# A three-level attention and expert block: a new order of the work, with 7 idle matrix products in place of 37

**Profile.** One profiled execution on the slowest core, in us unless ns is written; L12 is line 12 of the kernel. 1 busy time (PEld: TensorE's weight loads), 2 busy tenths in 40 slices (PEclk: granted clock), 3 DMA queues, 4 the chain that ended last, 5 costly groups with the idle time before them and its releaser, 6 DMA issues.

```text
span 333.1 us, 5605 instructions; the slowest of 8 cores (325.4 to 333.1 us)
## 1 busy us (share of the span) xinstructions
PE 307.0 (92%) x2098; PEld 217.7 (65%) x2098; DVE 197.0 (59%) x447; ACT 126.0 (38%) x236; POOL 52.6 (16%) x66
## 2 busy tenths in 40 slices
PE   7599999999899988998988996998999999999996
PEld 3487978876577557664543434564458687888884
DVE  0664174377553747689674766488485479476361
ACT  1331442232360515334544542533656036053340
POOL 1620001111000101010100167010701420404000
PEclk9897797899998999999999998999999999999999
DMA  6938868328794350583016691000000000000000
GB/s 156 308 70 180 190 130 188 71 48 177 159 192 141 67 125 0 124 183 78 2 41 152 200 221 40 2 0 3 0 1 2 1 33 0 1 33 0 32 2 31
DMA packets 21837, 28.20 MB, mean 85 GB/s; under 512 B 4157, under 2 KB 11827, under 8 KB 21811
## 3 DMA queue, kind: packets, MB, share of 16 engines
q1 hardware_dynamic: 21427, 27.75, 35.4%
q10 hardware_dynamic: 384, 0.10, 0.1%
HBM read 7.78 MB, written 1.05 MB: 27 GB/s over the span
## 4 chain that ended last, share of the span: by engine, by line
PE 77%; SPq 6%; DVE 5%; DMA 4%; ACT 4%; issue 3%; POOL 0%; DVEq 0%
PE gen L953 21%; PE st L1043 9%; PE gen L1182 7%; PE sum L1063 7%; PE o L1063 6%; SPq L484 6%; PE gen L1013 4%; PE st L953 4%; PE gen L1118 3%; PE o L1079 3%; DMA stacked<-pack 2%; PE st L1182 2%; PE st L1079 2%; DMA probs<-x 2%; PE gen L1166 2%
## 5 line engine op out<-in xcount | busy, mean ns | idle before, releaser
L659 ACT ACTIVATE probs<-st 128x512 f32<-128x512 f32 (+2 forms) x112 | 61.6, 577 | 76.8 <-PE st L1043 60.2
L759 DVE TENSOR_REDUCE mx<-gen 128x1 f32<-128x512 f32 (+3 forms) x109 | 68.6, 671 | 17.8 <-PE gen L1013 15.5
L1043 PE MATMUL st<-stacked 97*128 97x512 f32 (+3 forms) x184 | 50.6, 359 | 8.8 <-issue 4.5
L1043 PEld LDWEIGHTS st<-stacked 97*128 97x128 f32 x184 | 31.0, 201 | 26.6 <-issue 11.9
L574 POOL TENSOR_TENSOR xt_lo<-o_n,xt_hi 128x512 fp32r<-128x512 f32 (+2 forms) x12 | 14.2, 1185 | 157.4 <-DVE xt_hi L794 157.4
L1063 PE MATMUL sum<-probs,ones 128*32 128x512 f32 (+4 forms) x368 | 30.2, 443 | 0.1
L1063 PE MATMUL o<-probs,v_sb 128*32 128x512 f32 (+4 forms) x368 | 29.1, 427 | 0.5 <-ACT v_sb L637 0.5
L1013 PE MATMUL gen<-stacked 96*128 96x512 f32 (+1 forms) x80 | 24.8, 373 | 3.1 <-DMA stacked<-pack 2.7
L1182 PE MATMUL gen<-late 128*128 128x256 f32 x108 | 25.1, 381 | 0.0
L1182 PEld LDWEIGHTS gen<-late 128*128 128x128 f32 x108 | 19.8, 190 | 2.8
L1013 PEld LDWEIGHTS gen<-stacked 96*128 96x128 f32 x80 | 13.8, 193 | 12.0 <-DVE mx L759 5.0
(11 more groups left out here) (196 smaller groups left out, 562.3 us busy)
## 6 DMA issues: line engine op xcount, KB each, us to landing
stacked<-pack SPq DMA_DIRECT2D x144, 128.0 KB, 2.5
late<-winT SPq DMA_DIRECT2D x3, 768.0 KB, 7.2
late<-rw SPq DMA_DIRECT2D x2, 512.0 KB, 4.7
late<-x SPq DMA_DIRECT2D x1, 1024.0 KB, 9.0
late<-rw SPq DMA_DIRECT2D x1, 1024.0 KB, 10.6
out<-late SPq DMA_DIRECT2D x4, 256.0 KB, 2.1
late<-woutT SPq DMA_DIRECT2D x3, 256.0 KB, 6.4
probs<-x SPq DMA_DIRECT2D x1, 512.0 KB, 6.8
```

Of the source, the lines that this page charges most:

```text
L659: ac.activation(queries(probs[:, (k - 1) % 2, g * BANK:(g + 1) * BANK]), queries(st[:, g % 2 * BANK:(g % 2 + 1) * BANK]), ACT.Exp, scale=S ...
L759: ve.tensor_reduce(mx[:, slot(number(l, u, hg)), t0:t0 + n], bk[:, 0:n * lev.width].rearrange("p (t k) -> p t k", k=lev.width), AX_X, ALU. ...
L1043: last = te.matmul(st[:, c:c + qv], stacked[0:97, slot(h), 0, g, c0 + kt * P:c0 + (kt + 1) * P], stacked[0:97, slot(h), 1, g, c0:c0 + qv], ...
```

**Timings so far.**

| | us |
|---|---|
| median of the time before | 333.65 |
| the profiled execution's own time | 334.93 |
| its span on the slowest core (core 5) | 333.1 |
| spans of all 8 cores | 325.4 to 333.1 |
| TensorE matmul busy | 307.0 (92%) |
| VectorE busy | 197.0 (59%) |
| ScalarE busy | 126.0 (38%) |
| GpSimd busy | 52.6 (16%) |

**Task.**

```python
def _forward(x, params):              # 3 levels, 8 heads of 32
    chunk, cur = 128, x
    for level in range(3):
        stride = chunk - 64
        outs = [_mha(cur[:, i:min(i + chunk, L)], *params[level]) for i in range(0, L, stride)]
        cur = jnp.concatenate(outs, axis=1)[:, :L]
        chunk *= 2
    return cur
...
x = x + attn(layernorm(x))
# 8 routed experts, 2 chosen per token by sqrt(softplus(logit)), and one shared expert
x = x + ffn(layernorm(x))
```

**Modification.** Only the string `ORDER` is replaced. It holds the same work, in another sequence. The maxima (`S`) of a group stand more spread among the score products of the group before it, the joined weights of level 1 (`C1`) and the preparations `A`, `B` stand at other places among the score products of level 0, and the words `W` drop from 16 with 37 products in all to 2 with 7 (one of 6 near the start, one of 1 near the end; the 5 products of 512 columns that are issued ahead of everything are not in the string and stay). Below are the start, samples of the middle and the end; every old line with a `W` is among them.

```diff
-T0 T1 W6 K0 Q0 K1 S0.0 S0.1 S0.2 Q1 W1 S0.3 S1.0 S1.1 S1.2 S1.3 M0 A1 C1.0 W1 V00.2 R0 M1 B1 V00.0 R1
-ST K2 ST C1.1 ST Q2 K3 ST S2.0 C1.2 Q3
-ST S2.1 S2.2 S2.3 : C1.3 M2 ST ; S3.0 S3.1 S3.2 R2 W3 S3.3 ST ST
-ST A2 ST M3 W1 ST ST R3 V01.2 : ; : V01.0
-ST ; ST K4 ST ST Q4 : S4.0 S4.1 K5 S4.2 S4.3 Q5 ; C2.0 V10.2 S4.4 S4.5 S4.6 S4.7 W4 M4 S5.0 C2.1 K6 S5.1 S5.2
-  S5.3 R4 Q6
...
-ST ST : ST ST V11.2 M5 R5 W1 S6.0 V10.0 B2 S6.1
...
-ST S6.5 ST ST S6.6 : S6.7 ST V11.0 M6 : ; W2 S7.0 R6 ; S7.1 S7.2 S7.3
...
-ST S7.6 ST S7.7 K9 Q8 M7 ST ST : : S8.0 R7 ; PR W1
-ST ST S8.1 S8.2 S8.3 ST Q9 S8.4 S8.5 S8.6 W3 ST S8.7 S8.8 ; : S8.9 S8.10
-ST V20.2 S8.11 ST S8.12 ST S8.13 S8.14 S8.15 W2 ; M8 P1 S9.0 R8 ST S9.1 S9.2 W1 : S9.3
...
-ST ST S10.14 ST S10.15 ST : M10 ; : ; R10
...
-ST W4 q0.2 ST c0 ST ST
...
-ST y0.01 q1.1 ST q1.2 ST y0.02 ST : : c1 ; ; d1 y0.10 y0.11 O4 a2 y0.12 n2 b1.0 w1.0 w1.1 O6 W2 b1.1 a3 w1.2 t2
-  w1.3 b1.2 n3 w1.4 w1.5 b1.3 w1.6 l2 u2 p2 W2 e2 q2.0 w1.7 b1.4 q2.1 q2.2 w1.8 y1.00 c2 t3 y1.01 y1.02 y1.10
-  y1.11 d2 y1.12 b2.0 w2.0 w2.1 l3 b2.1 u3 p3 e3 w2.2 w2.3 q3.0 b2.2 w2.4 q3.1 W3 q3.2 w2.5 c3 b2.3 w2.6 w2.7
-  b2.4 w2.8 y2.00 y2.01 y2.02 d3 y2.10 y2.11 y2.12 b3.0 w3.0 w3.1 b3.1 w3.2 w3.3 b3.2 w3.4 w3.5 b3.3 w3.6 w3.7
+T0 T1 W6 K0 Q0 K1 Q1 S0.0 A1 C1.0 S0.1 S1.0 S0.2 S0.3 B1 K2 M0 S1.1 S1.2 S1.3 R0 V00.2 V00.0 A2
+ST M1 Q2 ST C1.1 R1 ST K3 S2.0 C1.2 ST S2.1 S2.2 S2.3
+ST Q3 ST ST M2 : ST ; S3.0 V01.2 S3.1 S3.2 S3.3 R2 : ; M3
+ST ST C1.3 ST R3 ST V01.0 K4 Q4
+ST V10.2 S4.0 S4.1 S4.2 S4.3 ST ST : ; ST S4.4 S4.5 K5 Q5 : ; S4.6 S4.7 C2.0 V10.0 C2.1 M4 R4 S5.0 S5.1 S5.2 K6
+  Q6
...
+ST ST : M5 ST K7 B2 R5 S6.0 C2.3 S6.1 S6.2 Q7 ST
...
+ST ST : S8.8 S8.9 ; ST V20.0 V20.2 S8.10 S8.11 ST S8.12
+ST ST S8.13 S8.14 S8.15 : ST ST S9.0 M8 : ; ; R8 S9.1 S9.2 P1
...
+ST S10.15 ST S11.0 ST S11.1 S11.2 ST M10 : : ; ; S11.3 S11.4 R10 S11.5
...
+ST ST w0.8 q1.2 y0.00 : ST ST y0.01 : ; c1 ; d1 y0.02 y0.10 O4 a2 O6 y0.11 n2 a3 y0.12 b1.0 t2 w1.0 n3 w1.1
+  b1.1 l2 w1.2 w1.3 u2 b1.2 w1.4 p2 w1.5 b1.3 w1.6 w1.7 b1.4 e2 q2.0 w1.8 q2.1 q2.2 y1.00 y1.01 y1.02 y1.10 c2
+  t3 y1.11 d2 y1.12 b2.0 w2.0 w2.1 l3 b2.1 u3 p3 e3 w2.2 q3.0 w2.3 q3.1 q3.2 b2.2 w2.4 w2.5 b2.3 w2.6 w2.7 b2.4
+  c3 W1 w2.8 y2.00 y2.01 d3 y2.02 y2.10 y2.11 y2.12 b3.0 w3.0 w3.1 b3.1 w3.2 w3.3 b3.2 w3.4 w3.5 b3.3 w3.6 w3.7
```

More of the change, by code:

```diff
@@ L113 @@
 ORDER = """
-T0 T1 W6 K0 Q0 K1 S0.0 S0.1 S0.2 Q1 W1 S0.3 S1.0 S1.1 S1.2 S1.3 M0 A1 C1.0 W1 V00.2 R0 M1 B1 V00.0 R1
-ST K2 ST C1.1 ST Q2 K3 ST S2.0 C1.2 Q3
-ST S2.1 S2.2 S2.3 : C1.3 M2 ST ; S3.0 S3.1 S3.2 R2 W3 S3.3 ST ST
-ST A2 ST M3 W1 ST ST R3 V01.2 : ; : V01.0
-ST ; ST K4 ST ST Q4 : S4.0 S4.1 K5 S4.2 S4.3 Q5 ; C2.0 V10.2 S4.4 S4.5 S4.6 S4.7 W4 M4 S5.0 C2.1 K6 S5.1 S5.2
-  S5.3 R4 Q6
-ST C2.2 S5.4 S5.5 ST S5.6 C2.3 ST S5.7 ST K7
-ST ST : ST ST V11.2 M5 R5 W1 S6.0 V10.0 B2 S6.1
-ST S6.2 : ; Q7 ST S6.3 ST S6.4 ST ;
@@ L123 @@
-ST S6.5 ST ST S6.6 : S6.7 ST V11.0 M6 : ; W2 S7.0 R6 ; S7.1 S7.2 S7.3
-ST ST ST S7.4 K8 ST S7.5
-ST S7.6 ST S7.7 K9 Q8 M7 ST ST : : S8.0 R7 ; PR W1
-ST ST S8.1 S8.2 S8.3 ST Q9 S8.4 S8.5 S8.6 W3 ST S8.7 S8.8 ; : S8.9 S8.10
-ST V20.2 S8.11 ST S8.12 ST S8.13 S8.14 S8.15 W2 ; M8 P1 S9.0 R8 ST S9.1 S9.2 W1 : S9.3
[L128 to L132, removed]
@@ L133 @@
-ST S10.4 ST ST Q11 ST S10.5 S10.6
-ST : ; S10.7 : S10.8 S10.9 ST S10.10 ST ; S10.11 S10.12 ST S10.13
-ST ST S10.14 ST S10.15 ST : M10 ; : ; R10
[L136 to L139, removed]
-ST W4 q0.2 ST c0 ST ST
-ST ; ST : d0 ST ST b0.0 a1 n1 w0.0 w0.1 b0.1 w0.2 ; w0.3 t1 b0.2
-ST w0.4 w0.5 l1 : u1 b0.3 p1 ; ST w0.6 e1 w0.7 b0.4 ST w0.8 q1.0 y0.00 ST
@@ new lines @@
+ST M1 Q2 ST C1.1 R1 ST K3 S2.0 C1.2 ST S2.1 S2.2 S2.3
[3 more added lines that the diff above has]
+  Q6
+ST S5.3 ST C2.2 V11.2 ST S5.4 S5.5 S5.6 ST S5.7
+ST ST : M5 ST K7 B2 R5 S6.0 C2.3 S6.1 S6.2 Q7 ST
+ST S6.3 ; : ST ST S6.4 ST ; S6.5
+ST S6.6 ST S6.7 PR ST ST : M6 : ; ; R6 S7.0
+ST ST S7.1 V11.0 ST S7.2 ST S7.3 S7.4 K8 S7.5 Q8
+ST S7.6 S7.7 ST : ; M7 S8.0 S8.1 S8.2 ST K9 S8.3 S8.4 R7 ST Q9 S8.5 S8.6 S8.7
@@ new lines @@
+ST ST : S8.8 S8.9 ; ST V20.0 V20.2 S8.10 S8.11 ST S8.12
+ST ST S8.13 S8.14 S8.15 : ST ST S9.0 M8 : ; ; R8 S9.1 S9.2 P1
+ST ST S9.3 ST S9.4 ST
+ST S9.5 ST : ST PO K10 ST Q10
+ST S9.6 S9.7 ST ; : ST S9.8 S9.9 S9.10 ST S9.11 S9.12
+ST ST S9.13 ; S9.14 S9.15 ST : ST M9 ; PX : R9 ; S10.0
+ST ST K11 ST S10.1 Q11 ST
+ST S10.2 V21.2 S10.3 S10.4 S10.5 ST ST : ; S10.6 ST S10.7 S10.8
+ST S10.9 ST S10.10 S10.11 : ST ST S10.12 S10.13 ; S10.14
+ST S10.15 ST S11.0 ST S11.1 S11.2 ST M10 : : ; ; S11.3 S11.4 R10 S11.5
@@ new lines @@
+ST ST V21.0 ST S11.6 ST S11.7 O0 S11.8 a0 S11.9 n0
+ST ST : ST S11.10 ST ; S11.11
+ST ST S11.12 t0 O2 S11.13 ST ST l0 : S11.14
+ST u0 p0 e0 ; ST S11.15 q0.0 ST M11 q0.1 R11 q0.2 : ST ; :
+ST c0 ST ; ST ST
+ST d0 : b0.0 a1 w0.0 n1 ST w0.1 ST b0.1 ; t1 w0.2 ST w0.3 l1 :
+ST u1 p1 b0.2 w0.4 w0.5 ST b0.3 w0.6 e1 q1.0 q1.1 ST ST w0.7 ; b0.4
+ST ST w0.8 q1.2 y0.00 : ST ST y0.01 : ; c1 ; d1 y0.02 y0.10 O4 a2 O6 y0.11 n2 a3 y0.12 b1.0 t2 w1.0 n3 w1.1
+  b1.1 l2 w1.2 w1.3 u2 b1.2 w1.4 p2 w1.5 b1.3 w1.6 w1.7 b1.4 e2 q2.0 w1.8 q2.1 q2.2 y1.00 y1.01 y1.02 y1.10 c2
+  t3 y1.11 d2 y1.12 b2.0 w2.0 w2.1 l3 b2.1 u3 p3 e3 w2.2 q3.0 w2.3 q3.1 q3.2 b2.2 w2.4 w2.5 b2.3 w2.6 w2.7 b2.4
+  c3 W1 w2.8 y2.00 y2.01 d3 y2.02 y2.10 y2.11 y2.12 b3.0 w3.0 w3.1 b3.1 w3.2 w3.3 b3.2 w3.4 w3.5 b3.3 w3.6 w3.7
```

**Effect.** The edit saved 8.3% of the run time.

| | before | after |
|---|---|---|
| median of the time, us | 333.57 | 308.18 |
| the profiled execution's own time, us | 334.93 | 304.21 |
| span of the slowest core (core 5 in both), us | 333.1 | 302.3 |
| TensorE busy, us (instructions) | 307.0 (2098) | 284.4 (2038) |
| TensorE idle within the span, us | 26.1 | 17.9 |

The ratio of the times is 0.917 (95% interval 0.906 to 0.928): faster by about 8%. Medians here are of all runs, while ratios, and the gains worked out from them, go by fast runs alone (304.21 and 307.32 us of the new kernel's four), as a run in the slower state shows a lower clock on some cores.

What follows compares the result with a forecast made beforehand. The prediction took TensorE to bound the kernel, busy 307.0 of 333.1 us. From 333.65 us it took 6 us for removed idle products and 3 us for filled gaps, giving about 325 us, range 314 to 338.

Steps and rivals of the forecast that it cites:

- TensorE bounds the kernel, so what counts is which of its instructions go and which waits they covered: Whole kernel: TensorE busy 307.0 of 333.1 us, and the chain that ended last is 77% TensorE work.
- The gaps filled are worth 3 us, in two stretches of level 2: Stretches 160 to 180 and 200 to 220 us: TensorE idle 5.8 us, of which earlier maxima gain 3 us.
- Half of the idle products' time on the path comes back as waits: Score-bank and output-bank idle products: 17.3 us removed, 12 us on the path, half returning as waits, leaving 6 us gained.
- The rival, a clock that falls for want of idle products: Granted clock falls to 0.74 in 160-180 and 200-220 us, costing about 10 us; with new waits, near 343 us; slower 0.17.

**Why the prediction had the way right and the size wrong.**

The main cause of the measured gain is the new sequence of the work, in each of the three levels. The removal of the idle products pays only within it. Four kernels show this, by their time as a share of the time before:

| | 37 idle products | 7 idle products |
|---|---|---|
| old sequence | 1 | 1.018 |
| new sequence | 0.952 | 0.917 |

Of some 334 us, the new sequence alone takes off 16 us, and the removal of 30 idle products then another 12 us. In the old sequence the same removal cost 6 us (338.3 us as a median). At 7 idle products the sequence is worth 34 us. TensorE's waits in these kernels, in us on the slowest core of each, by what ended them:

| | before | old sequence, 7 | new sequence, 37 | after |
|---|---|---|---|---|
| DMAs that stack K and Q | 2.7 | 7.3 | 0.3 | 4.6 |
| maxima of VectorE | 1.7 | 4.6 | 0.3 | 0.3 |
| exponentials of ScalarE | 4.3 | 3.6 | 1.3 | 1.1 |
| nothing that the profile shows, ahead of score products | 4.5 | 2.1 | 3.9 | 0.9 |
| TensorE's idle time in all | 26.1 | 31.4 | 16.2 | 17.9 |

- **TensorE bounds the kernel, so what counts is which of its instructions go and which waits they covered.** This held. Its busy time fell from 307.0 to 284.4 us and its idle time from 26.1 to 17.9 us; the span fell by both.
- **The gaps filled are worth 3 us, in two stretches of level 2.** This step failed by the most. I counted 3 of 5.8 us of gaps as filled by the new places of the maxima. With 37 idle products in both orders the new sequence took off some 16 us: idle time fell by 9.9 us and busy time by 7.2 us (2.4 us of it in the idle products themselves). The levels gained 7.4, 4.7 and 7.1 us by it, so the gain was not in two stretches of one level. Cutting the order by stage, with 7 idle products, bore this out: the new order for level 0 alone took 330.9 us, for levels 0 and 1 316.4, throughout 308.2, and the old order for levels 0 and 1 with the rest new 330.6, all against 338.3 us for the old order.
- **Half of the idle products' time on the path comes back as waits.** This step failed too, by less. I took 17.3 us of idle products as removed, 12 us of it on the path, and let 6 us come back as waits for exponentials and maxima. In the new sequence 14.3 us of idle products went between 37 and 7 of them, and some 12 us of the kernel's time with them. The waits for exponentials and maxima did not grow; those for the stacking DMAs grew from 0.3 to 4.6 us, but the idle time in all by only 1.7 us. In the old sequence more than all of it came back, and mostly not as waits: 18.4 us of idle products went, the idle time grew by 5.3 us, and the rest of TensorE's work took 16.2 us longer, for which the lower clock is an estimate of 13.6 us. So the price of a filler was taken from the order that is left, and not from the one that comes. That 12 us on the path, read from the old order, is near what the removal was worth in the new one is luck, as in the old order it had the other sign.
- **No term for a higher clock.** The prediction knew the clock only as a danger. The granted clock of the slowest core rose from 0.964 to 0.977. Counting the share that was not granted over the span, as if TensorE bounded all of it, is an estimate of 12.0 us before and 7.0 us after, so 5.0 us of gain. With the 16.7 us by which the idle products' busy time fell (21.8 to 5.1 us) and the 8.2 us of idle time that makes 29.9 us, of 30.8 us by which the span fell. Between the two sequences at 7 idle products the same estimate is larger: 18.6 us of clock (0.924 to 0.977) beside 13.5 us of idle time, of 33.9 us by which the span fell.
- **The rival, a clock that falls for want of idle products.** It did not come true for the change, but in the old order it is real: with the 30 products taken out and nothing else changed, the mean clock of the eight cores was 0.924 to 0.953, against 0.964 to 0.978 before. After a wait of 2.62 us for the stacking DMAs the granted clock stood at 0.66, 0.50 and 0.56 in three stretches of 4 us; 0.50 is the lower of the two levels, 1.2 of 2.4 GHz. In the kernel before, with idle products and a wait of 1.44 us at the same place, it stood at 1.00. The Trainium skill, in "TensorE: Matmul & The Clock Gate", section "Part 1: The HAM clock gate", says that the throttled state is the default and that activity releases it; the trace agrees, with 0.50 behind the wait and 1.00 where there was less of one. Idle products did not keep it up everywhere: in the kernel before, an idle time of 2.75 us that ended at 204.2 us was followed by 0.62 from 204 to 208 us. And waits are not all of it: in the new kernel it was 0.57 from 92 to 96 us, behind 24 products with a single column and no wait. The price that I gave the rival was too high by its own rule, as the second of its two stretches stood at 0.91 already: 20 x 0.26 + 20 x 0.17 is 8.6 us, not 10.
- **What of the sequence it is.** This is shown at one place and open for the rest. A stack of K and Q takes 12 DMAs, issued one after another; in level 1, from the first issue to the rough score that reads it, it was 10.8 us in the old order without idle products, with a wait of 2.62 us, and 10.3 us in the new order, with none. The new order began 7.4 us ahead of the transpose of the maxima before it, the old one 6.0 us, and a product of the group before fills what is left. Of the last three groups the projections of K and Q are complete 24, 24 and 29 score products ahead of the group where they were 21, 21 and 25; that this makes the gain there was not isolated. Between the kinds of words it stays open. The projections, maxima and rows moved alone to their new places gave 362 us, the sums and products with V alone 360, the weight preparation alone 339, and the attention's whole sequence without the places of the weights and experts 341: none gains over the old order's 338 beyond its interval. Such mixes also bring waits of their own (one of 5.1 us in the last of them, where the new order waits 0.5 us), so they do not price the kinds.

**What to carry to other kernels.**

What an idle product is worth belongs to the order it stands in: the same 30 products saved about 6 us in one order of this kernel and cost about 12 in another. To price the removal of filler together with a new order, ask what stands at each of its places afterwards, and add idle time, filler and clock as three terms. An order can be tested by cutting it at a stage boundary, where gains added up to within 3 us here; moving one kind of word through a whole order brought new waits here and priced nothing.

**What the runs showed of the hardware.**

- In the old order without the 30 idle products TensorE's granted clock behind a wait of 2.62 us was 0.66, 0.50 and 0.56 in three stretches of 4 us, in the last two of which it was busy for 3.74 and 4.00 us. I had not expected waits of this size to matter beyond their own length.
- A busy TensorE had a lower clock as well: behind 24 products with a single column it was 0.57 in a stretch of 4 us of the new kernel in which TensorE was busy throughout.
- 12 DMAs on one queue, each writing a part of one stack, took 7.5 to 7.7 us to issue, some 0.6 us each, and the product that reads the stack ran 10.3 to 10.8 us after the first issue.
- The same 2038 instructions on TensorE showed 304.8 us of busy time in the old order with 7 idle products and 284.4 us in the new one. Busy time therefore holds the clock too, and is no measure of work done; the share of the clock not granted is an estimate of 18.6 of these 20.4 us. The Trainium skill, in "Trainium Kernel Development and Optimization", section "Performance Expectations", says that matmul busy time is a bad metric of how near a kernel is to its roofline, because matmuls are pipelined. The trace agrees that it is a bad one, with these 20.4 us, but here most of it is the clock and not the pipelining.
